# First unit of a two-layer WKV kernel on VectorE: the decay ahead of the second chunk's cap, that cap between the first scans, k's transfers ahead of x's

## The chip, the cores and the metric

One core of one Trainium2 chip runs the whole program. The metric is device microseconds (us) for one execution. The engines are TensorE (PE in the profile, PEld for its weight loads), VectorE (DVE), ScalarE (ACT), GpSimd (POOL) and SyncE (SP), which issues the transfers. Each engine works through its own list of instructions in order and waits for others by semaphores.

## What is computed

Two layers run on x (4 x 512 x 512), with k = v = `fside`. Each layer first forms a bidirectional weighted sum along time (WKV):

```
ek  = exp(min(k, 30));  ekv = ek * k
a_t = a_(t-1) * decay + ekv_t         (forward and reversed: nf, nb; the same with ek: df, db)
euk = exp(min(u + k, 30))
num = nf + nb - ekv + euk * k;        den = df + db - ek + euk
out = sigmoid(x) * num / den * (0.8 + 0.2 * tf)
decay = exp(-exp(w)) * (0.5 + 0.5 * tf);  tf = sigmoid(sum(cond))
```

Layer 0 follows it with a router (softmax, top 8 of 64, a bias mixed from an expert table), layer 1 with a gated feed-forward network whose weights come out of a 16-entry table by index. Each adds its result to x.

## The kernel before, in words

Time runs along the free dimension (512 elements), and the 512 channels are four chunks of 128 partitions. A **unit** is one chunk of one layer of one batch row, so a row has eight units: layer 0 chunks 0 to 3, then layer 1 chunks 0 to 3. `block_first` does the first two rows (16 units, u = 0 to 15) while nothing else is needed; `block_rest` builds the weights from the table, multiplies with them and does the other two rows meanwhile. The change lies at the start of `block_first`, which every engine enters at the start of the program.

What one unit does, and where (lines are those of the profile before):

- SP loads k and x of a row, 256 KB for each chunk (L269), into buffers of their own (`kb`, `xb`). Three small constant transfers (cond, w, u) go first, four late ones (lut, router and expert tables) after row 0.
- DVE caps k at 30 (`cap`, L540, out to `ek`), once for each chunk; ACT takes its exponential in place (`ek_of`, L294).
- ACT forms `eu` = exp(k + u) (`eu_of`, L304); POOL caps it (L431) and multiplies it by k (L435, `ev`). POOL also forms `ekv` = ek * k (`weigh`, L404).
- DVE runs four scans, `fd` and `bd` on `ek` (L544, L546), then `fn` and `bn` on `ekv`.
- PE adds fd, bd and eu in PSUM by products with the identity (L460, `ps_g` or `ps_u`), then fn, bn and ev (`ps_d`).
- DVE takes the denominator out of PSUM (`guard`, L554); ACT forms its reciprocal as exp(-ln) (L373, L375); POOL forms den * rec for one Newton step (`refine`, L396); DVE joins these to the quotient (`finish`, L565 and L570), one unit late: `finish(u - 1)` stands ahead of `guard(u)`.

Four sets of buffers (NQ = 4) let units overlap. DVE's list for a unit is: scans, the next chunk's cap where one is due, `finish(u - 1)`, `guard(u)`. ACT takes the sigmoids of x for a whole row at once (`sigmoid_x`, L310), with a table load ahead and another behind it (L336), because the exponential and the sigmoid lie in different tables.

The decay needs tf. ACT forms exp(-sum cond) and exp(-exp(w)) (L1506, L1507, L1509, semaphore `setup_exp`), and `constants_dve(late=False)` turns these with four small instructions (L1544 to L1546, L1540) into the decay column for row 0, in PSUM, which the scans read. `constants_dve(late=True)` (L1549 on) does the other rows and the coefficients of later rounds, behind the first four scans.

Of the kernel before, what the change touches and what calls it, by code (L numbers as in the profile page):

```python
# [15 lines left out]
CC = C // P  # L16
# [161 lines left out]
def row(a, b, c):  # L178
    return a.rearrange("b c p t -> (b c p) t")[bass.ds((b * CC + c) * P, P), :]


def block_first(nc, v):
# [4 lines left out]
    ps_a, k_first, x_first = (v[n] for n in "ps_a k_first x_first".split())  # L187
# [6 lines left out]
    def unit(u):  # L194

        r, i = divmod(u, HU)
        return r, i, i % CC, i // CC

    def chunk_at(u):

        if u < U and unit(u)[3] == 0:
            return unit(u)[0], unit(u)[2]
# [13 lines left out]
    def tail(table, u, behind=0):  # L216

        return [(r, c) for r in range(R2) for c in table.get(u - HU * (r + 1) + 1 - behind, ())]

    with ExitStack() as tmp:  # L220
        def t(name, shape, dt=F32):
            return sb(f"{name}_first", shape, dt, tmp)
# [15 lines left out]
        kb = [kb0, [t(f"kb1{c}", [P, T]) for c in range(CC)]]  # L238
        xb = [xb0, [t(f"xb1{c}", [P, T]) for c in range(CC)]]
# [26 lines left out]
        @block.sync  # L266
        def _(sp):
            def load(a, dst, sems, r, c):
                sp.dma_start(dst[r][c][:, :], row(a, r, c)).then_inc(sems[r][c], 16)  # L269

            load_constants(nc, v, sp, late=False)
            load(k, kb, k_first, 0, 0)
            load(x, xb, x_first, 0, 0)
            for c in range(1, CC):
                load(k, kb, k_first, 0, c)
                load(x, xb, x_first, 0, c)
            load_constants(nc, v, sp, late=True)
            for c in range(CC):
                load(k, kb, k_first, 1, c)
                load(x, xb, x_first, 1, c)  # L280

            for j in range(2):
                load_idx(v, sp, j)
            for n in range(R2 * CC):
                r, c = divmod(n, CC)
                sp.wait_ge(S["x1_ready"], n + 1)
                sp.dma_start(row(x1_dram, r, c), x1s[c][:, :]).then_inc(v["x1_first"][c], 16)
            next_round(sp)

        @block.scalar  # L290
        def _(act):
            def ek_of(r, c):
                act.wait_ge(S["k_capped"], r * CC + c + 1)
                nc.scalar.activation(ek[c][:, :], ek[c][:, :], ACT.Exp).then_inc(S["ek_ready"], 1)  # L294

            def eu_of(u):
                r, i, c, layer = unit(u)
                act.wait_ge(k_first[r][c], 16)
                if u >= NQ:

                    act.wait_ge(S["den_sum"], u - NQ + 1)
                    act.wait_ge(S["lifted"], u - NQ + 1)
                n = layer * CC + c
                nc.scalar.activation(eu[u % NQ][:, :], kb[r][c][:, :], ACT.Exp,  # L304
                                     bias=u_in[:, n:n + 1]).then_inc(S["e_ready"], 1)

            def sigmoid_x(r):
                for c in range(CC):
                    act.wait_ge(x_first[r][c], 16)
                    nc.scalar.activation(base0[r][:, c, :], xb[r][c][:, :], ACT.Sigmoid).then_inc(S["t0_ready"], 1)  # L310
# [19 lines left out]
            constants_act(nc, v, act)  # L330
            ek_of(0, 0)
            eu_of(0)
            ek_of(0, 1)
            eu_of(1)
            sigmoid_x(0)
            nc.scalar.preload_act_table_set("natural_log_exp_and_others")  # L336
            for u in range(U):
                r, i, c, layer = unit(u)
# [192 lines left out]
        def _(dve):  # L531
            V = nc.vector

            def cap(r, c):

                dve.wait_ge(k_first[r][c], 16)
                if r >= 1:
                    dve.wait_ge(S["den_scans"], 2 * (HU * (r - 1) + CC + c + 1))
                    dve.wait_ge(S["ekv_ready"], CC * (r - 1) + c + 1)
                V.tensor_scalar(ek[c][:, :], kb[r][c][:, :], KMAX, None, ALU.min).then_inc(S["k_capped"], 1)  # L540

            def scan_pair(src, fwd, bwd, d, done):

                V.tensor_tensor_scan(fwd[:, :], d.to_broadcast([P, T]), src[:, :], 0.0, ALU.mult,  # L544
                                     ALU.add).then_inc(done, 1)
                V.tensor_tensor_scan(bwd[:, T - 2::-1], src[:, T - 1:0:-1], d.to_broadcast([P, T - 1]), 0.0, ALU.add,  # L546
                                     ALU.mult).then_inc(done, 1)

            def guard(u):

                dve.wait_ge(S["den_sum"], u + 1)
                if u >= NQ:
                    dve.wait_ge(S["newton"], u - NQ + 1)
                V.tensor_scalar(den[u % NQ][:, :], ps_den[u % 2][:, :], DEN_MIN, None,  # L554
                                ALU.max).then_inc(S["den_ready"], 1)
# [40 lines left out]
            def find_top():  # L596
                dve.wait_ge(S["logits_done"], r + 1)
                dve.wait_ge(v["late_consts_in"], 64)
                link(V.tensor_tensor(logits[:, :, :], ps_a[:, 0:TT * E].rearrange("p (t e) -> p t e", e=E),
                                     rb[:, None, :].to_broadcast([P, TT, E]), ALU.add))  # L600
                linked()
                for n in range(TT):
                    link(V.max(top8[:, n, :], logits[:, n, :]))
                linked()
                V.tensor_scalar(neg_max[:, :], top8[:, :, 0], -1.0, None, ALU.mult).then_inc(S["top_done"], 1)
                for n in range(TT):
                    link(V.match_replace(marked[:, n, :], top8[:, n, :], logits[:, n, :], TAKEN))
                linked()

                link(V.tensor_tensor(marked[:, :, :], marked[:, :, :], logits[:, :, :], ALU.not_equal))  # L610
# [8 lines left out]
                                ALU.mult).then_inc(S["picked"], 1)  # L619

            cap(0, 0)
            cap(0, 1)
            constants_dve(nc, v, dve, late=False)
            for u in range(U):
                r, i, c, layer = unit(u)
                q = u % NQ
                d = ps_dec[:, r, layer * CC + c:layer * CC + c + 1]
                dve.wait_ge(S["ek_ready"], r * CC + c + 1)
                if u >= NQ:
                    dve.wait_ge(S["den_sum"], u - NQ + 1)  # L630
                scan_pair(ek[c], fd[q], bd[q], d, S["den_scans"])
                dve.wait_ge(S["ekv_ready"], r * CC + c + 1)
                if u >= NQ:
                    dve.wait_ge(S["num_sum"], u - NQ + 1)
                scan_pair(ekv[c], fn[q], bn[q], d, S["num_scans"])
                if u == 0:
                    constants_dve(nc, v, dve, late=True)
                if i == 6:
                    find_top()
                if chunk_at(u + 2):  # L640
                    cap(*chunk_at(u + 2))
                if u >= 1:
                    finish(u - 1)
                guard(u)
                if u == HU + 1:
                    constants_lut(nc, v, dve)
                if HU + 1 <= u <= HU + 4:
                    take_bit(V, v, dve, 0, u - HU - 1)
                if u == HU + 4:
                    take_bit(V, v, dve, 1, 0)  # L650
                if i == 6:
                    weigh_top()
                if i == 7:
                    lower_picked(nc, v, dve, r + 1, ps_pick, ph, pl)
                for r1, c1 in tail(MIXED, u):
                    weigh_base0(r1, c1)
                    residual(r1, c1)
                for r1, c1 in tail(BASE1, u):
                    gate_base1(S, dve, V, r1, c1)
# [10 lines left out]
def load_idx(v, sp, j):  # L670

    sp.dma_start(v["idx_sb"][j % 2], v["idx"][j]).then_inc(v["idx_in"][j % 2], 16)
# [812 lines left out]
def load_constants(nc, v, sp, late):  # L1485

    small = {"cond": v["cond_t"], "w": v["w_in"], "u": v["u_in"]}
    big = {"lut": v["lut_in"], "router_b": v["rb"], "expert_b": v["eb"], "router_w": v["rw"]}
    for n, dst in (big if late else small).items():
        src = v[n]  # L1490
        if n in ("lut", "router_b"):
            src = src.to_broadcast([P, src.shape[1]])
        if n == "router_w":
            sp.dma_start(dst[:, :, :], src).then_inc(v["late_consts_in"], 16)
        elif late:
            sp.dma_start(dst[:, :], src).then_inc(v["late_consts_in"], 16)
        else:
            sp.dma_start(dst[:, :], src).then_inc(v["consts_in"], 16)
# [114 lines left out]
```

## Time and profile before

| | us |
|---|---|
| median of 3 runs | 697.37 (696.92 to 702.29) |
| the profiled execution | 698.49 |
| its span, first to last instruction | 696.7 |
| outside the span | 1.8 |

| engine | busy us | share of the span |
|---|---|---|
| PE | 546.9 | 78% |
| DVE | 541.7 | 78% |
| ACT | 401.3 | 58% |
| POOL | 259.3 | 37% |

The program has three stretches: `block_first` up to about 152 us, in which DVE is nearly always busy; the building of the weights with products in between; and, from about 595 us to the end, products alone. Times in the rows below count from the first instruction of the span. A row of the timeline reads: start, duration, engine, line, operation, out<-in, count, and in brackets how long the engine had been idle before it and what ended that.

### The profile page before, as it was taken

The page shows a single profiled execution, that of the slowest core. Times are in us where ns is not written, and L with a number is a line of the kernel's source. Part 1 is how long each engine was busy: PE and PEld are TensorE (multiplying, and loading weights), DVE is VectorE, ACT ScalarE, POOL GpSimd, SP SyncE. Part 2 cuts the span into 40 slices and gives each one's busy share as a digit, 9 for nine tenths or more (in the row PEclk, how much of TensorE's full clock was granted, in tenths as well). Part 3 has the DMA queues.
Part 4 walks back from the last instruction along what each step waited for, and adds up shares of the span by engine and source line. Part 5 has one row for each costly group of instructions (what it writes and reads, how often), then busy time and mean ns, then how long its engine had stood idle before and what let it go on. Part 6 is the DMA issues. An engine that isn't in the chain of part 4 may idle for free.

```text
span 696.7 us, 6126 instructions
## 1 busy us (share of the span) xinstructions
PE 546.9 (78%) x1994; PEld 384.9 (55%) x1994; DVE 541.7 (78%) x635; ACT 401.3 (58%) x477; POOL 259.3 (37%) x189
## 2 busy tenths in 40 slices
PE   3889986851566666676489999875999996899998
PEld 1334333421445555454368778554778764688886
DVE  5999999979999999989768887587897977411113
ACT  5326325859998999769357775264777536111111
POOL 3785665640000000002266774455698462100000
PEclk9999999985688889888789999897999999899999
DMA  7000000010000000000302200214111020310001
GB/s 261 21 1 0 16 31 16 0 72 11 13 12 11 12 11 11 12 0 16 135 16 75 62 16 16 61 61 141 71 35 42 17 60 30 121 61 0 1 0 62
DMA packets 16384, 28.04 MB, mean 40 GB/s; under 512 B 2464, under 2 KB 4000, under 8 KB 16352
## 3 DMA queue, kind: packets, MB, share of 16 engines
q1 hardware_dynamic: 16352, 27.65, 12.1%
q8 instruction: 16, 0.26, 0.2%
q14 instruction: 16, 0.13, 0.1%
HBM read 19.25 MB, written 8.39 MB: 40 GB/s over the span
## 4 chain that ended last, share of the span: by engine, by line
PE 20%; DVE 19%; issue 17%; POOL 12%; ACT 8%; DMA 1%; DVEq 0%; POOLq 0%; ACTq 0%
DVE ring L1372 8%; PE ps_g L1148 7%; PE ps_u L1148 7%; PE ps_d L1179 6%; POOL packed L1082 3%; ACT ring L698 3%; DVE ring L1411 3%; ACT L896 2%; POOL km_rounds L1070 2%; DVE wl L1377 2%; POOL packed L1086 2%; POOL ek_rounds L1062 1%; DVE packed L679 1%; POOL packed L1078 1%; DMA xs_rounds<-in_x 1%
## 5 line engine op out<-in xcount | busy, mean ns | idle before, releaser
L698 ACT ACTIVATE ring<-packed,lut_in,lut_d 128x1536 f32<-128x1536 uint8 (+1 forms) x104 | 144.2, 1460 | 11.6 <-DVE ring L1372 11.5
L1148 PE MATMUL ps_g<-xh,wh 128*128 128x512 f32 x144 | 68.5, 476 | 89.8 <-DVE wl L1377 69.5
L1148 PEld LDWEIGHTS ps_g<-xh,wh 128*128 128x128 f32 x144 | 32.5, 226 | 103.2 <-DVE wl L1377 73.4
L1062 POOL TENSOR_SCALAR ek_rounds<-kb_rounds 128x512 f32<-128x512 f32 x16 | 27.1, 1692 | 167.2 <-DMA kb_rounds<-in_k 166.0
L1247 DVE TENSOR_TENSOR ps_u<-act_h,ps_u 128x512 f32<-128x512 f32 x35 | 24.2, 691 | 76.2 <-PE ps_u L1148 70.4
L1372 DVE COPY_PREDICATED ring<-packed,ring 128x3072 f32<-128x3072 uint8 (+1 forms) x26 | 80.6, 3106 | 0.8 <-PEq L220 0.8
L896 ACT ACT_TABLE_LOAD x54 | 69.3, 1283 | 1.0
L935 ACT ACTIVATE hh<-ps_u 128x512 fp32r<-128x512 f32 x35 | 20.9, 597 | 83.6 <-DVE ps_u L1247 83.6
L1148 PE MATMUL ps_g<-xh,wl 128*128 128x512 f32 x144 | 65.6, 456 | 0.0
L1148 PE MATMUL ps_g<-xl,wh 128*128 128x512 f32 x144 | 65.2, 453 | 0.0
L1148 PE MATMUL ps_u<-xh,wh 128*128 128x512 f32 x144 | 58.9, 409 | 0.5 <-DVE hl L1252 0.5
L1148 PE MATMUL ps_u<-xh,wl 128*128 128x512 f32 x144 | 57.9, 402 | 0.0
L1148 PE MATMUL ps_u<-xl,wh 128*128 128x512 f32 x144 | 57.6, 400 | 0.0
L1179 PE MATMUL ps_d<-hh,wh 128*128 128x512 f32 x144 | 57.2, 397 | 0.0
L1179 PE MATMUL ps_d<-hl,wh 128*128 128x512 f32 x144 | 56.9, 395 | 0.0
L1179 PE MATMUL ps_d<-hh,wl 128*128 128x512 f32 x144 | 56.9, 395 | 0.0
L943 ACT ACTIVATE act_h<-ps_g 128x512 f32<-128x512 f32 x35 | 20.9, 598 | 53.9 <-PE ps_g L1148 53.7
L1405 DVE COPY_PREDICATED ring<-packed,ring 128x3072 f32<-128x3072 uint8 (+1 forms) x13 | 41.2, 3165 | 0.4
L1265 DVE TENSOR_TENSOR_SCAN s_rounds<-ps_b,ini_rounds,s_rounds 128x512 f32<-128x512 f32 x32 | 40.4, 1272 | 0.0
L373 ACT ACTIVATE rec_first<-den_first 128x512 f32<-128x512 f32 x16 | 10.1, 630 | 47.9 <-DVE den_first L554 47.9
L1148 PEld LDWEIGHTS ps_g<-xl,wh 128*128 128x128 f32 x144 | 32.5, 226 | 8.5
L1148 PEld LDWEIGHTS ps_g<-xh,wl 128*128 128x128 f32 x144 | 33.0, 229 | 7.3
(233 smaller groups left out, 1342.5 us busy)
## 6 DMA issues: line engine op xcount, KB each, us to landing
kb_rounds<-in_k SPq DMA_DIRECT2D x16, 256.0 KB, 2.6
packed<-in_idx SPq DMA_DIRECT2D x11, 192.0 KB, 2.4
kb_first<-in_k SPq DMA_DIRECT2D x8, 256.0 KB, 5.5
xb_first<-in_x SPq DMA_DIRECT2D x8, 256.0 KB, 5.7
base_rounds<-in_x SPq DMA_DIRECT2D x8, 256.0 KB, 4.1
xs_rounds<-x_scratch SPq DMA_DIRECT2D x8, 256.0 KB, 3.0
y<-xs_rounds SPq DMA_DIRECT2D x8, 256.0 KB, 2.1
xs_rounds<-in_x SPq DMA_DIRECT2D x8, 256.0 KB, 3.0
```

The costliest lines, as they stand in the source:

```text
L698: return nc.scalar.activation(dst, bit0, ACT.Identity, bias=v["lut_in"][:, 2 * n:2 * n + 1], scale=v["lut_d"][:, n:n + 1])
L896: nc.scalar.preload_act_table_set(name)
L935: nc.scalar.activation(hh[j % 2][:, :], ps_u[:, :], ACT.Copy).then_inc(S["h_hi"], 1)
L1062: G.tensor_scalar(ek[u % 2], kb[u % 2], KMAX, None, ALU.min).then_inc(S["k_capped"], 1)
L1082: G.tensor_scalar(den[u % 2], den[u % 2], DEN_MIN, None, ALU.max).then_inc(S["den_ready"], 1)
L1148: ins = nc.tensor.matmul(out, w[at][:, a], m[:, c, :], start=c == 0 and n == 0, stop=c == CC - 1 and n == 2)
L1179: ins = nc.tensor.matmul(ps_d[c][:, :], w[at][0:K, a], m[j % 2][0:K, :], start=at == 0 and n == 0, stop=at == FJ - 1 and n == 2)
L1247: V.tensor_tensor(ps_u[:, :], act_h, ps_u[:, :], ALU.mult).then_inc(S["h_full"], 1)
L1265: V.tensor_tensor_scan(s[u % 2][:, h, ::-1], columns(ps_dec[:, 2:4, :], u).to_broadcast([P, T]), s[u % 2][:, h, ::-1], ini[u % 2][:, h:h + ...
L1372: V.copy_predicated(even, mask[:, None, :].to_broadcast([P, 2, mask.shape[1]]), odd).then_inc(pairs_done, 1)
L1405: V.copy_predicated(first, mask[:, None, :].to_broadcast([P, 2, mask.shape[1]]), second).then_inc(fours_done, 1)
L1411: V.copy_predicated(first[:, 0, :], bits[2][:, cols], first[:, 1, :]).then_inc(weight_full, 1)
```

## The change

Three edits. On SP all four transfers of k for row 0 go out ahead of all four of x. On ACT `eu_of(1)` goes ahead of `ek_of(0, 1)`. On DVE the cap of chunk 1 leaves its place ahead of the four decay instructions and stands between the second and the third scan of unit 0.

```diff
@@ sync
-            load(k, kb, k_first, 0, 0)
-            load(x, xb, x_first, 0, 0)
-            for c in range(1, CC):
+            for c in range(CC):
                 load(k, kb, k_first, 0, c)
+            for c in range(CC):
                 load(x, xb, x_first, 0, c)
@@ scalar
             ek_of(0, 0)
             eu_of(0)
+            eu_of(1)
             ek_of(0, 1)
-            eu_of(1)
             sigmoid_x(0)
@@ vector
             cap(0, 0)
-            cap(0, 1)
             constants_dve(nc, v, dve, late=False)
...
                 scan_pair(ek[c], fd[q], bd[q], d, S["den_scans"])
+                if u == 0:
+                    cap(0, 1)
                 dve.wait_ge(S["ekv_ready"], r * CC + c + 1)
```

In the order of instructions VectorE's start reads as follows before (a scan is printed as SCALAR_TENSOR_TENSOR; `ek_first<-kb_first` is a cap, `ps_b<-dec,tf` the decay):

```order
1 L540 TENSOR_SCALAR ek_first<-kb_first 128x512 x2
2 L1544 TENSOR_SCALAR tf<-tf 128x4
3 L1545 RECIPROCAL tf<-tf 128x4
4 L1546 TENSOR_SCALAR tf<-tf 128x4
5 L1540 TENSOR_SCALAR ps_b<-dec,tf 128x8
6 L544 SCALAR_TENSOR_TENSOR fd_first<-ps_b,ek_first 128x512
7 L546 SCALAR_TENSOR_TENSOR bd_first<-ek_first,ps_b 128x511
8 L544 SCALAR_TENSOR_TENSOR fn_first<-ps_b,ekv_first 128x512
```

And the same place on VectorE in the changed kernel:

```order
1 L539 TENSOR_SCALAR ek_first<-kb_first 128x512
2 L1544 TENSOR_SCALAR tf<-tf 128x4
3 L1545 RECIPROCAL tf<-tf 128x4
4 L1546 TENSOR_SCALAR tf<-tf 128x4
5 L1540 TENSOR_SCALAR ps_b<-dec,tf 128x8
6 L543 SCALAR_TENSOR_TENSOR fd_first<-ps_b,ek_first 128x512
7 L545 SCALAR_TENSOR_TENSOR bd_first<-ek_first,ps_b 128x511
8 L539 TENSOR_SCALAR ek_first<-kb_first 128x512
9 L543 SCALAR_TENSOR_TENSOR fn_first<-ps_b,ekv_first 128x512
```

The second cap moved down by six instructions, from ahead of the decay to behind the first two scans; everything behind the scans stands as it did.

ScalarE's list at the start, before (`ek_first` is the exponential of a capped chunk, `eu_first` that of k + u, `base_first` the sigmoids):

```order
5 L294 ACTIVATE ek_first<-ek_first 128x512
6 L304 ACTIVATE eu_first<-kb_first,u_in 128x512
7 L294 ACTIVATE ek_first<-ek_first 128x512
8 L304 ACTIVATE eu_first<-kb_first,u_in 128x512
9 L310 ACT_TABLE_LOAD
10 L310 ACTIVATE base_first<-xb_first 128x512 x4
```

And in the changed kernel:

```order
5 L293 ACTIVATE ek_first<-ek_first 128x512
6 L303 ACTIVATE eu_first<-kb_first,u_in 128x512 x2
7 L293 ACTIVATE ek_first<-ek_first 128x512
8 L309 ACT_TABLE_LOAD
9 L309 ACTIVATE base_first<-xb_first 128x512 x4
```

The exponential of chunk 1, which waits for the moved cap, is now the last instruction ahead of the table load and the sigmoids.

## Rows read from the trace of the kernel before

**Rows 1.** The page: busy us of each engine, share of the span, instructions.

```profile
PE 546.9 (78%) x1994; PEld 384.9 (55%) x1994; DVE 541.7 (78%) x635; ACT 401.3 (58%) x477; POOL 259.3 (37%) x189
```

**Rows 2.** Busy time by stretch: length, PE, PEld, DVE, ACT, POOL, granted clock, DMA.

```profile
17.00:52.00 35.00, 30.27 (x65) 11.57 (x64) 33.63 (x37) 10.71 (x18) 28.99 (x22) 0.95 0.04 15
52.00:152.00 100.00, 83.61 (x239) 38.73 (x238) 92.82 (x142) 53.84 (x82) 60.81 (x46) 0.96 0.06 21
```

**Rows 3.** Timeline of VectorE, from its first instruction to the first denominator.

```profile
4.87 0.43 DVE L540 TENSOR_SCALAR ek_first<-kb_first 128x512 f32<-128x512 f32 x1 [4.87 <-DMA kb_first<-in_k]
6.57 1.09 DVE L540 TENSOR_SCALAR ek_first<-kb_first 128x512 f32<-128x512 f32 x1 [1.28 <-DMA kb_first<-in_k]
7.58 0.57 DVE L1544 TENSOR_SCALAR tf<-tf 128x4 f32<-128x4 f32 x1
...
8.87 1.22 DVE L544 TENSOR_TENSOR_SCAN fd_first<-ps_b,ek_first 128x512 f32<-128x512 f32 x1
10.01 1.19 DVE L546 TENSOR_TENSOR_SCAN bd_first<-ek_first,ps_b 128x511 f32<-128x511 f32 x1
11.12 1.20 DVE L544 TENSOR_TENSOR_SCAN fn_first<-ps_b,ekv_first 128x512 f32<-128x512 f32 x1
...
13.34 0.14 DVE L1549 TENSOR_SCALAR osc<-tf 128x4 f32<-128x4 f32 x1
...
14.96 0.43 DVE L540 TENSOR_SCALAR ek_first<-kb_first 128x512 f32<-128x512 f32 x1
16.77 0.69 DVE L554 TENSOR_SCALAR den_first<-ps_g 128x512 f32<-128x512 f32 x1 [1.39 <-PE ps_g L460]
```

**Rows 4.** Timeline of ScalarE, the same stretch.

```profile
4.32 0.21 ACT L1509 ACTIVATE dec<-dec 128x8 f32<-128x8 f32 x1
5.33 0.63 ACT L294 ACTIVATE ek_first<-ek_first 128x512 f32<-128x512 f32 x1 [0.80 <-DVE ek_first L540]
...
8.95 1.28 ACT L310 ACT_TABLE_LOAD   x1
...
12.45 1.28 ACT L336 ACT_TABLE_LOAD   x1
...
17.50 0.63 ACT L373 ACTIVATE rec_first<-den_first 128x512 f32<-128x512 f32 x1 [1.45 <-DVE den_first L554]
```

**Rows 5.** Timeline of GpSimd, units 0 and 1.

```profile
7.46 1.57 POOL L431 TENSOR_SCALAR eu_first<-eu_first 128x512 f32<-128x512 f32 x1
9.11 1.26 POOL L435 TENSOR_TENSOR ev_first<-eu_first,kb_first 128x512 f32<-128x512 f32 x1
...
18.87 1.27 POOL L396 TENSOR_TENSOR dr_first<-den_first,rec_first 128x512 f32<-128x512 f32 x1 [7.26 <-ACT rec_first L375]
...
21.79 1.26 POOL L435 TENSOR_TENSOR ev_first<-eu_first,kb_first 128x512 f32<-128x512 f32 x1
```

**Rows 6.** Timeline of TensorE: unit 0's start, around unit 2's start, and unit 11.

```profile
11.25 2.08 PE L460 MATMUL ps_g<-fd_first,ident 128*128 128x512 f32 x2 [7.34 <-DVE bd_first L546]
...
24.44 1.02 PE L460 MATMUL ps_d<-ev_first,ident 128*128 128x512 f32 x2
27.62 2.06 PE L460 MATMUL ps_g<-fd_first,ident 128*128 128x512 f32 x2 [2.16 <-DVE bd_first L546]
...
117.92 1.12 PE L460 MATMUL ps_u<-fd_first,ident 128*128 128x512 f32 x2 [2.19 <-DVE bd_first L546]
```

**Rows 7.** Timeline of VectorE, units 1 and 2.

```profile
21.84 1.49 DVE L540 TENSOR_SCALAR ek_first<-kb_first 128x512 f32<-128x512 f32 x1
23.26 0.75 DVE L565 SCALAR_TENSOR_TENSOR ps_d<-ps_d,osc,rec_first 128x512 f32<-128x512 f32 x1
...
32.19 0.69 DVE L554 TENSOR_SCALAR den_first<-ps_g 128x512 f32<-128x512 f32 x1 [1.03 <-PE ps_g L460]
```

**Rows 8.** The chain that ended last: start, us, what; the end's first products.

```profile
595.18 5.46 PE ps_g L1148 x12
...
603.72 2.79 PE ps_d L1179 x12
```

## Prediction, made before the changed kernel ran

> **What bounds the kernel now.** I read the page first: VectorE and TensorE are busy 78% of the span each [rows 1], so neither bounds all of it, and the stretch has to be read. The change touches only the first 15 us or so. The busy time by stretch says what that is worth. From 17 to 52 us VectorE works 33.63 of 35 us, from 52 to 152 us 92.82 of 100, and no other engine comes near [rows 2]. So the first block is VectorE's list run nearly without a gap, and what its first units begin earlier, the block should end earlier. Behind it everything waits for what the block leaves, by semaphores and not by the clock. Two things are fixed in time: the first transfers, and the level of TensorE's clock, which a shift may catch otherwise.
>
> Then the timeline of the start, engine by engine. VectorE caps chunk 0 at 4.87, when its k lands, waits 1.28 us for the k of chunk 1, caps that from 6.57 and needs 1.09 us for it, does four small instructions for the decay from 7.58, and starts the first scan only at 8.87 [rows 3]. None of what the scan needs is late: the last input of the decay is formed at 4.32 + 0.21 = 4.53, the exponential of chunk 0 is there at 5.33 + 0.63 = 5.96 [rows 4]. What holds the scan is the cap that stands ahead of it, first for its transfer, then for its long duration. TensorE starts as the second scan ends, at 11.25 [rows 6], and the first denominator is taken at 16.77, after VectorE idled 1.39 us for TensorE [rows 3]. So unit 0 hangs on this line: second scan, TensorE's three sums, `guard`.
>
> **The decay ahead of the cap.** The first cap is issued at 4.87 and lets the next instruction go about 0.35 us later, at 5.2 (the cap of 0.43 at 14.96 stands for one alone) [rows 3]. The four decay instructions took 8.87 - 7.58 = 1.29 us, of which the first had 0.57; a like one at 13.34 took 0.14 [rows 3], so without whatever held it they take about 0.9. GpSimd can hold nothing up between 5.2 and 6.1, since its first product waits for that exponential, 5.96. The first scan can then go at 5.2 + 0.9 = 6.1, just behind the exponential at 5.96. That is 2.76 us ahead of 8.87. The second scan follows 1.14 later, at 7.25, as it did (10.01 - 8.87), and lets the next one go at 8.36 (11.12 - 10.01 = 1.11).
>
> **What TensorE makes of it.** It now starts at 11.25 - 2.76 = 8.49. Its sums of unit 0 took until 16.77, thus 5.52 us, and the two-product group at 11.25 took 2.08 us where one at 24.44 took 1.02 [rows 6]: these are the two levels, 1.2 and 2.4 GHz, though the clock record does not show the first. I assume the same slow start, so `guard(0)` comes at 8.49 + 5.52 = 14.01, again 2.76 earlier. If the clock rises sooner, VectorE's own list is the limit, below.
>
> **The cap between the scans.** It is issued at 8.36, in the middle of GpSimd's cap of `eu`, which runs from 7.46 to 9.03 [rows 5]. What a cap costs there no row shows. The bounds are 0.43 us with GpSimd idle (14.96) [rows 3] and 1.49 us where GpSimd's product began 0.05 us ahead of it (21.84 on VectorE, 21.79 on GpSimd) [rows 5, 7]. That cap ended at 23.33, 0.28 behind the product (23.05), and the one at 6.57 ended at 7.66, 0.2 behind the start of GpSimd's next instruction. I take the same here: it ends about 9.3, and the third scan goes at 9.24, so 0.88 us are put in ahead of it. The other two scans take 2.22 (13.34 - 11.12), to 11.46; the late constants 1.62 (14.96 - 13.34), to 13.08; the cap of chunk 2 some 0.35, to 13.43 [rows 3]. VectorE is ready for `guard(0)` at 13.43 and TensorE at 14.01. So 0.58 us of slack hide the moved cap, and if it waited the whole 1.49 us, 0.6 longer than taken, it would just be felt. The Trainium skill, SBUF — State Buffer, section Who interferes with whom, has it that VectorE's two-port modes, which a capping tensor_scalar can enter, and GpSimd share a port pair as an exclusive lock, and whoever issues second blocks until the first is done. By that rule the cap waits for 9.03 and not for the product behind it; the rows at 6.57 and 21.84 agree, and it gives the same sum.
>
> **ScalarE.** The exponential of chunk 1 waits for the cap and runs from 9.36 to 10.0. Then come table load, four sigmoids and table load. The first load began at 8.95, so they all move back by 1.05 us: the second load, at 12.45 with 1.28 us, now ends at 14.77 [rows 4]. Behind it wait the exponential of chunk 2 (cap ready at 13.4) and the logarithm of unit 0, which goes at about 15.3 instead of 17.50. It gains 2.2 and not 2.76, and so does GpSimd, whose `refine(0)` goes at 16.68 instead of 18.87 [rows 4, 5]. Does VectorE wait for that? `finish(0)` stands behind four scans and a cap. The scans start at 14.01 + 0.61 = 14.62 and end at 19.08. The reciprocal is ready at 16.6 and GpSimd's product at 18.0. Neither is late.
>
> **k ahead of x.** The k of chunk 1 gets x's place, 0.5 us earlier in the queue, and is wanted at 8.36, behind its landing of 6.57 [rows 3]. The sigmoids want x from 11.3 on. The last x is issued in the same place as before. I cost this at nothing; with the cap left where it was it would be worth up to 0.5 us.
>
> **Unit 1 and unit 2.** The cap of chunk 3 took from 21.84 to 23.26, 1.42 us, because it was issued with GpSimd's product [rows 5, 7]. Now VectorE comes to it at 19.08, and GpSimd's list is only 2.19 us earlier: its cap of `eu`, which ended 0.08 ahead of the product at 21.79, ends at 19.52 and began 1.5 before that. By the same reading the cap lets the next one go at about 19.75, thus 0.67 us instead of 1.42: another 0.75 us. The bounds are 0.35 us in all (gain 1.07) and, if it were held past the product behind too, until 21.1 (loss 0.6). The gain stands at 3.5.
>
> `guard(2)` at 32.19 had waited 1.03 us for TensorE [rows 7]. TensorE had idled 2.16 us ahead of unit 2, its clock fell as it resumed, and a group of two took 2.06 instead of 1.02 [rows 6]. Now VectorE is 3.5 earlier and GpSimd only 2.2: TensorE gets `eu` of unit 1 at 19.52, ends the last pair of the denominator at 20.5 and the three of the numerator, at 0.9 each (one lasts 1.02 [rows 6] and overlaps the next), at about 23.3, and resumes when the second scan of unit 2 ends, at 24.1. That idle time is 0.8 instead of 2.16 us. I take it that the clock stays at 2.4 GHz and the wait goes: another 1.1 us. `guard(2)` then comes at 27.6 instead of 32.19, and the gain is 2.76 + 0.75 + 1.1 = 4.6 us. Of the 1.4 us that VectorE idles from 17 to 52 us [rows 2] this wait is 1.03, so nothing there takes it back.
>
> **The sum.** 698.49 - 4.6 = 693.9 us against the profiled execution. The median of the runs, 697.37, lies 1.12 below it, and so I put the forecast at 692.8.
>
> **The rivals.**
>
> *The clock falls at unit 2 all the same* (or did not fall in the runs without the profiler, so that there was no wait to save). An idle time of 2.16 us was followed by the fall, one of 2.19 us at 117.92 was not [rows 6]: the length alone doesn't decide. Gain 3.5, time 693.9; with the cap of chunk 3 no better than before, gain 2.8, time 694.6. Together 0.25.
>
> *The moved cap is held to the end of GpSimd's product too*, 10.37. For it speaks that GpSimd's instructions follow each other with 0.08 us between; against it, the cap at 6.57 got in between two of them [rows 3, 5]. Third scan at 10.6, `guard(0)` at 14.8 by VectorE's list, and the exponential and sigmoids 1.2 us later still, so that `refine(0)` gains but 1 us. Gain about 2 to 3 us, time 694.9: 0.07.
>
> *It doesn't do what it says*: the gain of the first units runs into a wait further on, and the block ends as before, 696.5 to 697.4. For it speaks that 7.2 us of VectorE's 100 in the later stretch are idle [rows 2]; against it, these waits hang on VectorE's own earlier work and move with it. 0.06.
>
> *Slower.* One mechanism: TensorE's clock falls in idle times in which it stayed up before. In the last stretch, where only TensorE is left, twelve products took 5.46 us at the low level and 2.79 at the high one [rows 8], so each such fall on the last chain costs 2.7 us. One leaves a gain of 1.9 (695.5), two make it slower, 698.2. The shift of 4.6 us moves every idle time against the clock, so it can be, but it can go the other way as well. Two or more falls net: 0.05. The opposite, a fall less, gives 690.1 to 691.7: 0.07.
>
> **The numbers.** My forecast has 0.5, 691.8 to 693.4. The range 690.6 to 696.0 takes in the first two rivals, one extra fall and one fall less; outside are the rest of these, no gain, and slower, together under 0.2. A measurement of this kernel can tell about 1% (7 us) from no change: faster than 690.4 has 0.04, slower than 704.3 has 0.01, within 1% has 0.95.
>
> **What would show it.** In the new trace: the first scan at 6.1; the moved cap from 8.4, ended by 9.3; TensorE's first sum at 8.5; `guard(0)` at 14.0 with 0.6 us of idle time ahead; the logarithm of unit 0 at 15.3; the cap of chunk 3 under 0.9 us; no wait at `guard(2)`, which comes at 27.6. A first scan later than 6.5, or a `guard(2)` later than 29, would make the first part wrong; a `guard(2)` on time and a span over 695 would put it on what comes behind.

## The result, and the profile after

The changed kernel takes 694.17 us (median of 22 runs, 690.32 to 699.12), the kernel before 696.89 us in the runs beside it. The ratio is 0.9956, with a 95% interval of 0.9938 to 0.9974: 3.1 us less, between 1.8 and 4.3. A second measurement of the same kernel (experiment e0 below) gave 0.9939 (0.9916 to 0.9961), 4.3 us less. (The ratio is taken over all runs; the medians themselves differ by 2.7 and 3.9 us.)

The forecast was 692.8 and a gain of 4.6 us. The direction was right and the time lies in the range, but above the 691.8 to 693.4 that the forecast had for itself, and the first interval leaves the gain of 4.6 out; the second takes it in.

| | before | after |
|---|---|---|
| profiled execution, us | 698.49 | 695.36 |
| its span | 696.7 | 693.6 |
| `guard(0)` / `guard(1)` / `guard(2)` | 16.77 / 24.64 / 32.19 | 14.03 / 21.92 / 28.35 |
| first instruction of the weights on VectorE | 152.25 | 150.75 |
| last chain of products begins | 595.18 | 592.08 |

The times of `guard(1)` and of the weights before come from the same timeline as [rows 3, 7]. VectorE's timeline after, the stretch of [rows 3] and [rows 7]:

```profile
4.89 0.43 DVE L539 TENSOR_SCALAR ek_first<-kb_first 128x512 f32<-128x512 f32 x1 [4.89 <-DMA kb_first<-in_k]
5.24 0.17 DVE L1544 TENSOR_SCALAR tf<-tf 128x4 f32<-128x4 f32 x1
...
6.12 1.22 DVE L543 TENSOR_TENSOR_SCAN fd_first<-ps_b,ek_first 128x512 f32<-128x512 f32 x1
7.26 1.19 DVE L545 TENSOR_TENSOR_SCAN bd_first<-ek_first,ps_b 128x511 f32<-128x511 f32 x1
8.37 0.40 DVE L539 TENSOR_SCALAR ek_first<-kb_first 128x512 f32<-128x512 f32 x1
8.68 1.22 DVE L543 TENSOR_TENSOR_SCAN fn_first<-ps_b,ekv_first 128x512 f32<-128x512 f32 x1
...
10.92 0.91 DVE L1549 TENSOR_SCALAR osc<-tf 128x4 f32<-128x4 f32 x1
...
14.03 0.69 DVE L553 TENSOR_SCALAR den_first<-ps_g 128x512 f32<-128x512 f32 x1 [0.29 <-PE ps_g L459]
...
19.10 1.51 DVE L539 TENSOR_SCALAR ek_first<-kb_first 128x512 f32<-128x512 f32 x1
...
28.35 0.68 DVE L553 TENSOR_SCALAR den_first<-ps_g 128x512 f32<-128x512 f32 x1
```

The first scan starts at 6.12 instead of 8.87, and `guard(0)` comes 2.74 us earlier. The moved cap took only 0.40 us. But the cap of chunk 3, at 19.10, took 1.51 us, as much as before [rows 7]. GpSimd's timeline says why:

```profile
7.49 1.74 POOL L430 TENSOR_SCALAR eu_first<-eu_first 128x512 f32<-128x512 f32 x1
...
16.14 1.27 POOL L395 TENSOR_TENSOR dr_first<-den_first,rec_first 128x512 f32<-128x512 f32 x1 [4.33 <-ACT rec_first L374]
...
19.06 1.27 POOL L434 TENSOR_TENSOR ev_first<-eu_first,kb_first 128x512 f32<-128x512 f32 x1
```

GpSimd gained 2.73 us here (18.87 to 16.14), not 2.19, and so its product stands 0.04 us ahead of VectorE's cap again. It gained so much because ScalarE's first table load moved back only half a microsecond, to 9.45 instead of the 10.0 I had worked out: the cap between the scans was over by 8.8 and not by 9.3. ScalarE after:

```profile
8.80 0.63 ACT L293 ACTIVATE ek_first<-ek_first 128x512 f32<-128x512 f32 x1 [1.59 <-DVE ek_first L539]
9.45 1.28 ACT L309 ACT_TABLE_LOAD   x1
...
14.78 0.61 ACT L372 ACTIVATE rec_first<-den_first 128x512 f32<-128x512 f32 x1
```

At unit 2 TensorE idled 2.17 us, as long as before [rows 6], but this time its products came at the high level, and `guard(2)` had no wait. The two lines of TensorE:

```profile
8.50 2.07 PE L459 MATMUL ps_g<-fd_first,ident 128*128 128x512 f32 x2 [4.59 <-DVE bd_first L545]
...
24.89 1.12 PE L459 MATMUL ps_g<-fd_first,ident 128*128 128x512 f32 x2 [2.17 <-DVE bd_first L545]
```

So the gain at `guard(2)` was 3.84 us. Then it shrank. These are VectorE's waits for the denominator in units 10, 12 and 13 after:

```profile
92.87 0.69 DVE L553 TENSOR_SCALAR den_first<-ps_g 128x512 f32<-128x512 f32 x1 [1.99 <-PE ps_g L459]
110.74 0.69 DVE L553 TENSOR_SCALAR den_first<-ps_g 128x512 f32<-128x512 f32 x1 [1.04 <-PE ps_g L459]
119.85 0.69 DVE L553 TENSOR_SCALAR den_first<-ps_u 128x512 f32<-128x512 f32 x1 [0.84 <-PE ps_u L459]
```

Before, the same three were:

```profile
95.33 0.69 DVE L554 TENSOR_SCALAR den_first<-ps_g 128x512 f32<-128x512 f32 x1 [0.65 <-PE ps_g L460]
113.19 0.69 DVE L554 TENSOR_SCALAR den_first<-ps_g 128x512 f32<-128x512 f32 x1 [1.03 <-PE ps_g L460]
```

and no wait in unit 13. The busy time by stretch, with the granted clock as the third number from the end, first before and then after:

```profile
88.00:96.00 8.00, 5.03 (x9) 2.08 (x9) 7.28 (x10) 0.43 (x1) 6.39 (x5) 0.79 0.09 33
115.00:121.00 6.00, 3.81 (x13) 1.65 (x11) 5.96 (x8) 1.87 (x4) 4.21 (x3) 1.00 0.01 3
304.00:308.00 4.00, 4.00 (x11) 3.09 (x11) 3.93 (x4) 0.67 (x3) 0.00 (x0) 0.55 0.00 0
```

```profile
88.00:96.00 8.00, 8.00 (x14) 3.09 (x12) 5.94 (x9) 1.88 (x3) 3.82 (x4) 0.70 0.00 1
115.00:121.00 6.00, 5.53 (x17) 3.07 (x18) 5.13 (x7) 0.42 (x1) 2.15 (x2) 0.72 0.01 3
304.00:308.00 4.00, 4.00 (x18) 3.23 (x17) 3.78 (x3) 2.78 (x4) 0.00 (x0) 0.95 0.00 0
```

The clock was lower in the first two stretches after than before, and the waits grew there by 1.34 and 0.84 us. In the third it was higher, and that gave 0.87 us back at one wait: VectorE's wait at the first of the last weights fell from 3.33 to 2.46 us, because the twelve products that ScalarE waited for took 4.62 instead of 5.50 us.

```profile
312.44 0.96 DVE L1377 TENSOR_TENSOR wl_last<-ring,wh_last 128x768 fp32r<-128x768 f32 x1 [3.33 <-ACT wh_last L978]
```

```profile
310.26 0.96 DVE L1377 TENSOR_TENSOR wl_last<-ring,wh_last 128x768 fp32r<-128x768 f32 x1 [2.46 <-ACT wh_last L978]
```

Just behind it VectorE's mask instructions gave back as much again, 0.87 us, and that was not TensorE's clock. The first took 0.42 instead of 0.75 us and the next two 0.68 instead of 1.02, while a tensor_scalar of GpSimd's beside them (L1062) took 4.14 instead of 2.46. The first of them before, and after:

```profile
317.14 0.75 DVE L679 TENSOR_SCALAR packed<-packed 128x768 int16<-128x768 int16 x1
```

```profile
314.92 0.42 DVE L679 TENSOR_SCALAR packed<-packed 128x768 int16<-128x768 int16 x1
```

The gain in this pair of executions, read off VectorE's rows, is 2.74 us at `guard(0)`, 2.72 at `guard(1)`, 3.84 at `guard(2)`, 2.46 in unit 10, 1.50 at the end of the block, and 3.10 at the last chain.

### The profile page after: what moved, and what is told of

The parts are those of the page before. It is cut to its first block, busy times and chain, and to the rows that moved or that the text cites. A ratio compares the mean times of both kernels' runs of the same rounds, so it can differ in the third digit from the quotient of the medians.

```text
span 693.6 us, 6126 instructions
## 1 busy us (share of the span) xinstructions
PE 546.5 (79%) x1994; PEld 383.9 (55%) x1994; DVE 541.1 (78%) x635; ACT 401.5 (58%) x477; POOL 265.0 (38%) x189
## 4 chain that ended last, share of the span: by engine, by line
PE 20%; DVE 20%; issue 17%; POOL 12%; ACT 7%; DMA 1%; DVEq 0%; POOLq 0%; ACTq 0%
DVE ring L1372 9%; PE ps_g L1148 7%; PE ps_u L1148 7%; PE ps_d L1179 6%; POOL packed L1082 3%; DVE ring L1411 3%; ACT L896 2%; POOL km_rounds L1070 2%; ACT ring L698 2%; DVE wl L1377 2%; POOL packed L1086 2%; POOL ek_rounds L1062 1%; POOL packed L1078 1%; DVE packed L679 1%; DMA xs_rounds<-in_x 1%
## 5 line engine op out<-in xcount | busy, mean ns | idle before, releaser
L1062 POOL TENSOR_SCALAR ek_rounds<-kb_rounds 128x512 f32<-128x512 f32 x16 | 28.7, 1796 | 166.6 <-DMA kb_rounds<-in_k 165.4
```

Source lines behind the costliest of these rows:

```text
L1062: G.tensor_scalar(ek[u % 2], kb[u % 2], KMAX, None, ALU.min).then_inc(S["k_capped"], 1)
```

## The experiments

Four theories of the gain and its shortfall were to be told apart: that it comes from VectorE's edit alone; that the transfers' order matters; that GpSimd's products (its instructions with two inputs) hold VectorE's caps while its tensor_scalar (one input) doesn't; and that TensorE's clock, not GpSimd or ScalarE, took part of the gain back. Ratios are to the kernel before, run on the same chip.

### e1 and e2: the parts alone

e1 is the kernel before with VectorE's edit only:

```diff
             cap(0, 0)
-            cap(0, 1)
             constants_dve(nc, v, dve, late=False)
...
                 scan_pair(ek[c], fd[q], bd[q], d, S["den_scans"])
+                if u == 0:
+                    cap(0, 1)
```

> Only VectorE's edit; SyncE's and ScalarE's orders as before. Theory A (the first scan hung on the cap ahead of it): first scan at 6.1 us, guard(0) at 14.0, guard(1) at 21.9 as in the full change, 2.7 us or more ahead of before; time 3 us under before. Theory B (k's earlier transfer carries a part): the k of chunk 1 lands at 6.5 as before, which is still ahead of 8.37, so B too can lose nothing at guard(0) unless the second exponential of eu, now behind the moved cap on ScalarE, delays unit 1; then guard(1) would be later than 21.9.

e2 is the change with these lines put back, so that only SyncE's and ScalarE's orders differ from before.

> SyncE's and ScalarE's edits without VectorE's. Theory A: the cap of chunk 1 still stands ahead of the first scan, but its k comes 0.5 us earlier, about 6.1. GpSimd's first product starts at 6.14. If the cap gets in ahead of it, it takes 0.43 us and the first scan goes at about 7.4 (1.5 us ahead of before), with guard(0) at 15.3; if the product is first, the cap is held to its end and the first scan goes at 8.3 to 8.9, guard(0) within 0.5 us of before (16.8). Theory B (transfers matter most): guard(0) at 14.

e1: 693.87 us, ratio 0.9950 (0.9930 to 0.9970). First scan at 6.10, `guard(0)` at 13.62, `guard(1)` at 20.78. All of the gain is there without the two other edits. ScalarE and GpSimd are 0.6 us later in it than in the change, and that is no harm but the opposite: the cap of chunk 3, itself 0.4 us earlier with `guard(0)`, comes ahead of GpSimd's product and takes 0.40 us. VectorE and GpSimd in e1:

```profile
18.69 0.40 DVE L540 TENSOR_SCALAR ek_first<-kb_first 128x512 f32<-128x512 f32 x1
```

```profile
18.07 1.48 POOL L431 TENSOR_SCALAR eu_first<-eu_first 128x512 f32<-128x512 f32 x1
19.64 1.27 POOL L435 TENSOR_TENSOR ev_first<-eu_first,kb_first 128x512 f32<-128x512 f32 x1
```

e2: 696.47 us, ratio 0.9994 (0.9983 to 1.0005), no measurable difference. In its trace k of chunk 1 was there at 5.65 and the cap took 0.43, but the first decay instruction was then held by GpSimd's product, 5.88 to 7.21:

```profile
5.65 0.43 DVE L539 TENSOR_SCALAR ek_first<-kb_first 128x512 f32<-128x512 f32 x1 [0.59 <-DMA kb_first<-in_k]
5.99 1.24 DVE L1543 TENSOR_SCALAR tf<-tf 128x4 f32<-128x4 f32 x1
```

```profile
5.88 1.33 POOL L403 TENSOR_TENSOR ekv_first<-ek_first,kb_first 128x512 f32<-128x512 f32 x1 [4.28 <-ACT ek_first L293]
```

The third decay instruction was held as well, though GpSimd ran its one-input tensor_scalar by then: issued 0.19 us behind the start of that, it took 0.44 instead of 0.17 us. GpSimd and VectorE:

```profile
7.29 1.49 POOL L430 TENSOR_SCALAR eu_first<-eu_first 128x512 f32<-128x512 f32 x1
```

```profile
7.48 0.44 DVE L1545 TENSOR_SCALAR tf<-tf 128x4 f32<-128x4 f32 x1
```

The first scan went at 8.22 and `guard(0)` came at 15.43. I had expected the cap to be held, or nothing; it was the instruction behind it. Those 1.3 us at `guard(0)` did not show in the median.

### e3: the cap of chunk 3 beside GpSimd's tensor_scalar

```diff
-                scan_pair(ekv[c], fn[q], bn[q], d, S["num_scans"])
+                scan_pair(ekv[c], fn[q], bn[q], d, S["num_scans"], chunk_at(3) if u == 1 else None)
...
-                if chunk_at(u + 2):
+                if chunk_at(u + 2) and u != 1:
                     cap(*chunk_at(u + 2))
```

(`scan_pair` puts the given cap between its two scans.)

> The change, and the cap of chunk 3 between the third and the fourth scan of unit 1, where GpSimd runs its cap of eu (17.49 to 18.98) and not a product. Theory: only GpSimd's two-input product holds VectorE's cap, its tensor_scalar does not; the cap takes 0.4 us instead of 1.51 and guard(1) comes at 20.8 instead of 21.92. Rival, the whole-instruction lock for every GpSimd instruction: the cap is held to 19.0, takes about 1.3, and guard(1) stays at 21.8. In the time: up to 1.1 us less than the change, if TensorE's clock doesn't take it back.

VectorE and GpSimd in e3:

```profile
17.92 0.40 DVE L539 TENSOR_SCALAR ek_first<-kb_first 128x512 f32<-128x512 f32 x1
...
20.73 0.68 DVE L555 TENSOR_SCALAR den_first<-ps_u 128x512 f32<-128x512 f32 x1
```

```profile
17.41 1.48 POOL L430 TENSOR_SCALAR eu_first<-eu_first 128x512 f32<-128x512 f32 x1
```

The cap lay wholly inside GpSimd's tensor_scalar and took 0.40 us; GpSimd's took 1.48, its usual time. `guard(1)` came at 20.73 as the theory had it.

The rule that I had cited from the Trainium skill (SBUF — State Buffer, section Who interferes with whom), that the one issued second blocks for the whole instruction, agrees with the rows beside GpSimd's two-input products, at 19.10 after and at 5.99 in e2. Beside this one-input instruction the measurement differs from it, and decides, for a cap that comes late enough: the three that were free of any hold were issued 0.51 (here), 0.62 (e1) and 0.88 us (after) behind its start. Small instructions issued 0.12 us (7.58 before, [rows 3, 5]) and 0.19 us (e2) behind its start were held for 0.3 to 0.4 us. So the one-input instruction is not free of holds near its start; no cap was issued there.

The time was 693.40 us, ratio 0.9959 (0.9942 to 0.9975): no better than the change as far as intervals of 1.2 us each way can tell, although its block ended at 148.24, 2.5 us ahead.

### e4 and e6: TensorE's idle times filled

Products of the identity with itself into the denominator's bank, overwritten by the real sums, in both the change (e4) and the kernel before (e6):

```diff
+                for n in range({2: 7, 7: 4, 10: 10, 12: 11, 13: 7, 15: 4}.get(u, 0)):
+                    nc.tensor.matmul(out[:, 0:P], ident[:, :], ident[:, :], start=True, stop=True)
                 pe.wait_ge(S["den_scans"], 2 * u + 2)
```

> The change, and products of the identity with itself into the denominator's bank (overwritten by the real sums) while TensorE would idle ahead of units 2, 7, 10, 12, 13 and 15 (7, 4, 10, 11, 7, 4 of them). Theory (the gain of 3.84 us at unit 2 shrinks to 2.46 and 1.5 because TensorE's clock falls in the idle times of 3.0, 3.3 and 2.2 us): the clock stays at 2.4 GHz up to 139 us, VectorE's waits of 1.99, 1.04 and 0.84 us for the denominator go, and the first block ends 3 to 4 us ahead of the change, at about 147 instead of 150.75; time 1.5 to 4 us under the change. Rival (the waits come from GpSimd's and ScalarE's lateness): the waits stay, or come back on another releaser, and the block ends within 1 us of 150.75.

> The kernel before with the same filling products as e4. Theory (the falls of TensorE's clock cost the first block its waits at units 2, 10 and 12): those waits go here too, and the block ends 1 to 2.8 us ahead of 152.25, less than the waits' sum of 2.8, because VectorE's next instruction then meets a GpSimd product; the time is 1 to 2 us under before. Then the change is worth, with the clock held up in both, what lies between this and e4 (147.64 at the block's end): 2.5 to 3.5 us at the end of the block. Rival: the fills do nothing for the time, ratio to before 1.000.

In e4 the granted clock stayed at 1.00 and all three waits went; the block ended at 147.64, as expected. Its stretches, to set beside those of after:

```profile
88.00:96.00 8.00, 6.36 (x16) 2.67 (x15) 7.93 (x11) 1.87 (x3) 5.38 (x5) 1.00 0.09 33
115.00:121.00 6.00, 6.00 (x39) 4.67 (x38) 5.96 (x9) 3.48 (x6) 2.06 (x2) 1.00 0.00 0
```

So the waits at units 10, 12 and 13 are the clock's. Part of what their removal gave went to another place: VectorE's next instructions now met a GpSimd product. A mask instruction (L681) took 1.04 us instead of 0.35, and the two gates of unit 12 took 2.36 instead of the 1.29 that they had at 114.33 before:

```profile
89.99 1.04 DVE L681 TENSOR_SCALAR packed<-packed 128x768 int16<-128x768 int16 x1
108.65 2.36 DVE L263 TENSOR_TENSOR base_first<-base_first 128x512 f32<-128x512 f32 x2
```

The time was 694.08 us, ratio 0.9961 (0.9945 to 0.9976): again no better than the change. The traces show where a part of the lead went. At the first of the last weights e3 and e4 waited 3.42 and 3.37 us, where the change had waited 2.46:

```profile
308.51 0.96 DVE L1379 TENSOR_TENSOR wl_last<-ring,wh_last 128x768 fp32r<-128x768 f32 x1 [3.42 <-ACT wh_last L980]
```

```profile
307.62 0.96 DVE L1379 TENSOR_TENSOR wl_last<-ring,wh_last 128x768 fp32r<-128x768 f32 x1 [3.37 <-ACT wh_last L980]
```

Behind that their mask instructions took the long durations of before. At the second of the last weights (318.06 in e3, 317.18 in e4, 318.97 after) their lead over the change was down from 2.5 and 3.1 us to 0.9 and 1.8. That is one trace of each; whether it goes so in most runs is not shown.

In e6 the waits at units 2, 10 and 12 went too, but a new one of 1.03 us came at unit 13, with the clock at 0.74 there. TensorE's idle time ahead of unit 13's products came behind the same fills and was as long as in e4, 2.99 against 2.98 us; in e4 the clock stayed up there. The block ended at 152.38, where 149.4 to 151.3 were expected. The ratio was 0.9985 (0.9967 to 1.0003), so unclear. Between e6 and e4 the change is worth 4.7 us at the block's end in the traces, where 2.5 to 3.5 were expected, and by the ratios, 0.9985 against 0.9961, 1.7 us, with an uncertainty as large.

### e0 and e9: the change again, and the helpful parts together

e0 is the change itself. e9 is e1 with the edit of e3 and the fills.

> The change itself, as the yardstick beside the next three on the same chip: 2.7 to 3.1 us under before (ratio 0.9956 in the first measurement). guard(0) at 13.6 or 14.0, by whether TensorE's clock rises ahead of the first sums' end. Theory (a coin in the first units): where guard(0) comes at 13.6, the cap of chunk 3 is issued ahead of GpSimd's product and takes 0.4 to 0.6 us; where it comes at 14.0, it takes 1.5.

> VectorE's edit alone, with the cap of chunk 3 between scans and the fills: all the parts that helped in a trace. If gains of the first block arrive at the end one for one, the block ends at about 147 and the time is 4 to 5 us under before (ratio 0.993 to 0.994). If they are partly taken back behind the block, as e3 and e4 suggest (ratios 0.9959 and 0.9961 though their blocks ended 2.5 and 3.1 us ahead of the change's), the ratio stays at 0.995 to 0.996.

e0: 693.58 us, ratio 0.9939 (0.9916 to 0.9961). In this execution the same program began better. The first sums were done a quarter of a microsecond sooner, and with that the cap of chunk 3 came ahead of GpSimd's product, which began at 19.17:

```profile
13.78 0.68 DVE L553 TENSOR_SCALAR den_first<-ps_g 128x512 f32<-128x512 f32 x1
...
18.84 0.53 DVE L539 TENSOR_SCALAR ek_first<-kb_first 128x512 f32<-128x512 f32 x1
...
27.10 0.69 DVE L553 TENSOR_SCALAR den_first<-ps_g 128x512 f32<-128x512 f32 x1
91.61 0.69 DVE L553 TENSOR_SCALAR den_first<-ps_g 128x512 f32<-128x512 f32 x1 [1.98 <-PE ps_g L459]
```

`guard(2)` came 5.09 us ahead of before. That is more than I had forecast, but 2.4 of it were lost again up to the block's end (149.57), where 2.7 were left. The waits at units 10, 12 and 13 (1.98, 1.04 and 0.87, where before had 0.65, 1.03 and none) make up 2.2 of that. The coin that I expected between 13.6 and 14.0 is real: two executions of one program fell on its two sides.

e9: 694.75 us, ratio 0.9955 (0.9933 to 0.9976), and its block ended at 149.57 instead of 147. The three parts do not add up. Its cap of chunk 3 was issued at 17.73, where GpSimd's product of 16.87 to 18.14 still ran, and took 0.69 us; and a wait of 0.98 at unit 13 was back, behind an idle time of TensorE of 2.98 us, the length that e4 had there without a fall.

### e8: how a shift passes through the rest

e4 with eight more scans as VectorE's last work of the first block:

```diff
             gate_base1(S, dve, V, R2 - 1, CC - 1)
+            d = ps_dec[:, 0, 0:1]
+            for n in range(8):
+                V.tensor_tensor_scan((fd[3], bd[3], fn[3], bn[3], eu[3], ev[3], den[0], den[1])[n][:, :],
+                                     d.to_broadcast([P, T]), ek[0][:, :], 0.0, ALU.mult, ALU.add)
             end_round(dve)
```

> e4 with eight more scans (8.9 us, their results unused) as VectorE's last work of the first block, so that the rest starts 8.9 us later and nothing else differs. Theory A (behind the block everything hangs on semaphores, so a shift passes one for one): time 8.9 us (within 1.5) over e4's 694.1, thus 703. Rival B (the rest absorbs part of a shift): under 7 us.

703.13 us, ratio 1.0066 (1.0044 to 1.0088). Against e4's median that is 9.0 us more, and by the two ratios 7.3 us (1.0066 - 0.9961 = 0.0105), uncertain by about 1.9 (the two half intervals, 0.0022 and 0.0016, together). In the traces the weights began at 157.13 instead of 147.64, 9.5 us later, and the span grew by 7.7 (699.7 - 692.0):

```profile
157.13 7.01 DVE L1378 COPY_PREDICATED ring<-packed,ring 128x3072 f32<-128x3072 uint8 x2 [0.81 <-PEq L220]
```

So most of a shift passes through. What doesn't is a fifth in the pair of traces, and by the ratios anything from almost nothing to two fifths (5.4 to 9.2 of 9.5 us); between theory A and rival B it stays open.

### e10: the cap behind the decay but ahead of the first scan

```diff
             cap(0, 0)
             constants_dve(nc, v, dve, late=False)
+            cap(0, 1)
...
-                if u == 0:
-                    cap(0, 1)
```

> The change, but the cap of chunk 1 directly behind the four decay instructions and ahead of the first scan, instead of between the second and the third. It is issued at 6.1 us, where GpSimd's product (6.14) begins. Theory (the place matters, because a product of GpSimd's holds a cap): if GpSimd is first, the cap is held to 7.5 or so, the first scan goes at 7.5, guard(0) at 15.2 to 15.4, and the time is 1 us or more above the change's; if the cap is first, it takes 0.4 us, the first scan goes at 6.4 and guard(0) at 14.0. Rival (only the decay's place matters): the same as the change within 0.4 us either way.

In the trace the cap came 0.03 us ahead of GpSimd's product and took 0.43, and the first scan went at 6.42:

```profile
6.07 0.43 DVE L539 TENSOR_SCALAR ek_first<-kb_first 128x512 f32<-128x512 f32 x1
...
13.63 0.68 DVE L553 TENSOR_SCALAR den_first<-ps_g 128x512 f32<-128x512 f32 x1
```

```profile
6.10 1.52 POOL L403 TENSOR_TENSOR ekv_first<-ek_first,kb_first 128x512 f32<-128x512 f32 x1 [4.50 <-ACT ek_first L293]
```

Its profiled execution took 693.82 us, but the median of its ten runs was 696.42, ratio 1.0002 (0.9982 to 1.0022): in the runs this place of the cap has none of the gain. That speaks against the rival, by which only the decay's place matters: the two intervals of the change end at 0.9974 and 0.9961. But e10 ran on another chip, without the change beside it. That the product is first in most of the runs, by those 0.03 us, would fit and cost 1.1 us; it was not seen, and does not explain the whole. The cause stays open.

## Why the prediction was right or wrong

**The decay ahead of the cap: right.** First scan at 6.12 (6.1 forecast), TensorE at 8.50 (8.49), `guard(0)` at 14.03 (14.01). e1 shows that VectorE's edit carries the gain, and e2 that the others bring none that can be measured. But VectorE's edit has two halves, and the earlier decay alone is not shown to be enough: e10 had it, with the first scan at 6.42 and `guard(0)` at 13.63 in its trace, and its runs gained nothing.

**k ahead of x at nothing: right** in the time. My aside that it would be worth up to 0.5 us with the cap left in its place is neither shown nor refuted: e2's interval goes from 1.2 us less to 0.3 more. The k of chunk 1 was there at 5.65 in its trace, 0.9 us earlier than before and not 0.5.

**The cap between the scans: mis-sized.** I took it to put in 0.88 us ahead of the next; it put in 0.31 (8.37 to 8.68), because GpSimd's one-input instruction did not hold it. GpSimd paid instead, 1.74 us for the cap of `eu`, against 1.49 in e2 and e10, where no cap of VectorE's lies inside it, and 1.57 before [rows 5]. On VectorE nothing came of it, since slack covered it either way. But the late constants lost 0.8 us to GpSimd's product at 10.92, which I had not costed, and the slack was 0.29 us, not 0.58. By way of ScalarE it spoilt the next term.

**The cap of chunk 3, 0.75 us: this step failed.** I had GpSimd 2.19 us earlier and VectorE 2.76, so that the cap would miss the product. Both were 2.7 earlier, and the cap met it again; it cost 1.43 us instead of 1.42. In e0, with the start a quarter of a microsecond better, the step came out after all, at 0.44. A term like this hangs on a few hundredths of a microsecond and ought to have been a chance, not a gain.

**The wait at `guard(2)`, 1.1 us: right, for another reason.** The wait went. But TensorE's idle time stayed at 2.17 us instead of falling to 0.8, and the clock did not fall this time. That the term came out is luck. What I had listed as a rival, that the length of the idle time alone doesn't decide, is what both traces show.

**"Nothing there takes it back" up to 52 us: right; behind it, wrong.** The sum carried 4.6 us unchanged from `guard(2)` to the end. That is the failed step for the size. After `guard(2)` the clock took 1.34 us in unit 10 and 0.84 in unit 13, and the block ended only 1.5 us ahead; the stretch from 300 to 330 us gave back 1.6 (1.31 us ahead at 305.82 after, 2.95 at 327.49), half of it by the clock. e4 shows these waits to be the clock's and no other engine's. I had given changes in the clock's falls 5 to 7 in 100 each way; in both traces of the change, after and e0, they took about 2.2 us, net of before's own waits, between `guard(2)` and the block's end.

**The rivals.** The nearest to what happened is the one with a smaller gain in the first units (693.9, 0.25), in its time; its mechanism, a fall at unit 2, was not it. That the gain would be hidden, and that it would be slower, are refuted by two measurements. To take the profiled execution as standing above the median was sound; the distance of 1.12 us was too small, for before's longer series gave 696.89, 1.60 below it.

## What to carry to other kernels

An instruction whose input is still on its way should not stand ahead of ones whose inputs are there: moving four small instructions past it gave the first scan 2.75 us, and the edit on that one engine was enough. Where the late one then goes matters too: between the second and the third scan the runs gained, directly ahead of the first scan (e10) they did not, for a reason that stays open. But what stands early in a long program arrives with less: of 3.8 and 5.1 us at `guard(2)` in two traces, 1.5 and 2.7 were left at the end of the block, and by the ratios the runs gained 3.1 and 4.3. Where VectorE and GpSimd run side by side, which of the two comes first by 0.04 us is worth 1.1 us, so look at which kind of GpSimd instruction lies beside a VectorE instruction. In these traces a cap was free beside a one-input one, half a microsecond or more behind its start; closer to its start only small instructions were seen, and they were held.

## What was not expected of the hardware

- A cap on VectorE (128x512, f32) took 0.40 us inside GpSimd's tensor_scalar (after at 8.37, e1 at 18.69, e3 at 17.92; 0.5 to 0.9 us behind its start), and 1.4 to 1.5 us when issued just behind the start of a GpSimd tensor_tensor. Even a 128x4 tensor_scalar was held 0.8 to 1.1 us by such a product (10.92 after, 5.99 in e2), and 0.3 to 0.4 us when issued 0.1 to 0.2 us behind the start of the one-input tensor_scalar (7.58 before, 7.48 in e2).
- An idle time of TensorE of 2.16 us was followed by the low level in the trace before, and one of 2.17 us by the high level after. One of 2.98 us was followed by the high level in e4 and by the low one in e9, at the same place.
- Improvements of 2.5 and 3.1 us at the end of the first block, seen in the traces of e3 and e4, did not show in their ratios, whose intervals are 1.1 to 1.2 us each way. One profiled execution of a kernel can stand 2.6 us under the median of its own runs (e10).
